# A Mamba stage on one core: three passes of conv output kept, the residual add moved, and the causal mask split between an exponent's picking matmul and a VectorE product

**Profiler page.** The page is one execution under the profiler, slowest core; times in us unless marked ns, Lnnn a source line. Parts: engine busy times, 40 slices in busy tenths (PEclk is TensorE's granted clock), DMA queues, the critical chain, the costliest instruction groups (busy, mean ns, idle before and its releaser), DMA issues. The chain is left out here.

```text
span 2473.8 us, 38842 instructions
## 1 busy us (share of the span) xinstructions
PE 1799.8 (73%) x11118; PEld 1477.4 (60%) x11183; DVE 1356.9 (55%) x3442; ACT 825.6 (33%) x1791; POOL 993.0 (40%) x1144
## 2 busy tenths in 40 slices
PE   3989644888888888888967898337774689447773
PEld 3568631677767777677754687326764266336663
DVE  4444374767766777767544444663344544753335
ACT  1322112444444445444412222114332333123331
POOL 2026441455555555555520165125553100135552
PEclk9999855999999999999968999568887677568987
DMA  5001120000000000000040011401112000301113
GB/s 183 0 14 41 48 51 0 1 1 1 1 1 1 1 1 1 1 1 1 1 149 0 10 39 35 145 14 38 39 37 92 1 0 0 111 20 38 38 36 121
DMA packets 60844, 81.39 MB, mean 33 GB/s; under 512 B 24720, under 2 KB 30896, under 8 KB 60720
## 3 DMA queue, kind: packets, MB, share of 16 engines
q1 hardware_dynamic: 46640, 51.01, 6.6%
q0 software_dynamic: 14080, 28.86, 4.2%
HBM read 54.93 MB, written 24.90 MB: 32 GB/s over the span
## 5 line engine op out<-in xcount | busy, mean ns | idle before, releaser
L650 POOL DMA_INDIRECT rows_in<-xn_rows,slot_token x220 | 221.5, 1007 | 462.0 <-SPq L643 396.1
L696 PE MATMUL ps<-w,inner_slot 128*128 x1760 | 265.8, 298 | 96.6 <-DVE y L787 66.0
L656 POOL DMA_INDIRECT y_rows<-y,slot_row x220 | 226.2, 1028 | 252.0 <-DVE y L787 140.3
L684 PE MATMUL ps<-gT,w_slot 128*128 128x128 f32 x1760 | 269.1, 302 | 53.4 <-ACT gT L718 46.3
L696 PEld LDWEIGHTS ps<-w,inner_slot 128*128 128x128 f32 x1760 | 237.0, 209 | 113.9 <-issue 113.5
L684 PEld LDWEIGHTS ps<-gT,w_slot 128*128 128x128 f32 x1760 | 244.5, 215 | 65.4 <-issue 44.4
L1426 DVE SCALAR_TENSOR_TENSOR cv<-ps,cw,cv 128x1021 f32<-128x1021 f32 (+2 forms) x192 | 244.9, 1275 | 11.9 <-ACT cv L1364 11.5
L764 DVE TENSOR_TENSOR hb<-ps,b 128x512 f32<-128x512 f32 x142 | 98.2, 692 | 278.0 <-PE ps L684 151.9
L1525 POOL TENSOR_TENSOR y<-t,sz 128x256 f32<-128x256 f32 x128 | 115.7, 904 | 306.4 <-DVE t L1462 306.4
L1503 POOL TENSOR_TENSOR xbc<-th,cv 128x1024 f32<-128x1024 f32 x64 | 151.0, 2360 | 67.7 <-DVE th L1431 67.7
L1269 PE MATMUL ps<-xnT,win 128*128 128x512 f32 x256 | 131.0, 637 | 25.5 <-DVE cv L1426 20.9
(11 more groups left out here) (246 smaller groups left out, 4187.3 us busy)
## 6 DMA issues: line engine op xcount, KB each, us to landing
w<-in_L_ffn_W SPq DMA_DIRECT2D x6, 2048.0 KB, 10.6
back<-y_rows SPq DMA_DIRECT2D x48, 256.0 KB, 5.4
xn_rows<-xn SPq DMA_DIRECT2D x32, 256.0 KB, 4.4
rows_in<-xn_rows,slot_token POOLq DMA_INDIRECT x220
y_rows<-y,slot_row POOLq DMA_INDIRECT x220
out_x<-x SPq DMA_DIRECT2D x8, 256.0 KB, 3.1
win<-in_L_attn_in_w SPq DMA_DIRECT2D x1, 1544.0 KB, 9.5
b<-in_L_ffn_b SPq DMA_DIRECT2D x2, 512.0 KB, 10.6
```

The costliest lines, as they stand in the source:

```text
L650: nc.gpsimd.indirect_dma_start(k.rows_in[:, q, :], None, k.xn_rows[:, :], bass.IndirectOffsetOnAxis(ap=k.slot_token[:, s:s + 1], axis=0)). ...
L656: nc.gpsimd.indirect_dma_start(kept, bass.IndirectOffsetOnAxis(ap=k.slot_row[:, s:s + 1], axis=0), k.y[:, s % RING, :], None).then_inc(sto ...
L684: ins = nc.tensor.matmul(h1[:, u, b * P:(b + 1) * P], w[:, b * P:(b + 1) * P], k.gT[:, r, :], start=True, stop=True)
L696: ins = nc.tensor.matmul(py[:, q % 2, :], k.inner_slot[:, q % RING, b * P:(b + 1) * P], w_dn[:, ds(e * (FB * D) + b * D, D)], start=(b == ...
```

**Old kernel.**

| what | us |
|---|---|
| time, median of 3 | 2481.39 (2480.21 to 2484.63) |
| the profiled execution's own time; its span | 2475.83; 2473.8 |
| PE / DVE / ACT / POOL busy, whole span | 1799.8 / 1356.9 / 825.6 / 993.0 |
| first and last start of M (L1443) | 438.8 and 1240.3 |
| stretch 800 to 900: PE / DVE / ACT / POOL busy | 87.09 / 70.51 / 49.35 / 56.90 |
| granted TensorE clock in that stretch, share of full | 0.97 |

**Task.**

```python
xBC = sum((xp[:, k:k + T, :] * conv_w[:, k] for k in range(D_CONV))) + conv_b
xBC = jax.nn.silu(xBC)
...
L = jnp.exp(_segsum(a))        # -inf above the diagonal: later tokens are masked
Yd = jnp.einsum('bcln,bcsn,bhcls,bcshp->bclhp', Cm, Bm, L, xdt)
...
y = y * jax.nn.silu(z)
y = y * jax.lax.rsqrt(jnp.mean(y * y, -1, keepdims=True) + 1e-05) * norm_w
return y @ out_w
```

**Modification.** Three things. (1) The conv output of a pass goes into one of three buffers (the third lies over `k.xn`) instead of two; pieces start 13 steps ahead of unit 0 instead of 11, and the silu waits for the y of three passes back. (2) VectorE's residual add of a unit moves from the start of the step after its output matmul to the same step, behind `summed`. (3) The `future` matmul goes: 32 spare rows of the transposed parts are constants, one for each four tokens, against which `pickQ` holds -1e30, which masks whole groups of four tokens; within a group of four the mask is a new VectorE product of CB with the triangle, `past`, from which M is then made (with the exponential cut at 3e38). TensorE's CB of the next unit waits for that product and no longer for M.

```diff
@@ mamba_scalars @@
+            do(G.memset(parts[:, :, QUADS:], 1.0))
+            do(G.affine_select(out=parts[:, :, QUADS:], in_=parts[:, :, QUADS:], compare_op=ALU.is_ge, fill=0.0, base=0,
+                               pattern=[[0, NT], [-4, P - QUADS]], channel_multiplier=1))
+            do(G.affine_select(out=parts[:, :, QUADS:], in_=parts[:, :, QUADS:], compare_op=ALU.is_ge, fill=0.0, base=3,
+                               pattern=[[0, NT], [4, P - QUADS]], channel_multiplier=-1))
+            do(G.affine_select(out=m.pickQ[:, :, :].rearrange("p e (h l) -> p (e h) l", h=MH),
+                               in_=m.pickQ[:, :, :].rearrange("p e (h l) -> p (e h) l", h=MH), compare_op=ALU.is_ge,
+                               fill=-1e30, base=4 * QUADS, pattern=[[0, MEH], [1, P]], channel_multiplier=-4))
...
-            do(V.memset(parts[:, :, :], 0.0))
...
-            pe.wait_ge(consts.sem, consts.at(2))
+            pe.wait_ge(consts.sem, consts.at(7))
@@ mamba_units @@
-    PIECE = 11
+    PIECE = 13
+    LARGE = 3e38
...
+    third = k.xn[:, :, :].rearrange("p (b j) d -> p b (j d)", b=NB)
+
+    def channels(pas, blk):
+
+        return third[:, blk, :] if pas % 3 == 2 else xbc[:, pas % 3, blk, :]
...
-                wait(pe, b["M"], u)
-                inc(nc.tensor.matmul(bankCB, xbc[:, pas % 2, 2, cols], xbc[:, pas % 2, 3, cols], start=True, stop=True),
+                wait(pe, b["masked"], u)
+                inc(nc.tensor.matmul(bankCB, channels(pas, 2)[:, cols], channels(pas, 3)[:, cols], start=True, stop=True),
...
-                nc.tensor.matmul(bankL, m.identb[:, :], m.future[:, :, :].rearrange("p h l -> p (h l)"),
-                                 start=True, stop=False, skip_group_check=True)
-                nc.tensor.matmul(bankL, rows, m.pickQ[:, e, :], start=False, stop=False, skip_group_check=True)
+                nc.tensor.matmul(bankL, rows, m.pickQ[:, e, :], start=True, stop=False, skip_group_check=True)
...
+            def mask(u):
+                wait(dve, b["cb"], u + 1)
+                wait(dve, b["XB"], u + 1)
+                wait(dve, b["M"], u)
+                inc(V.tensor_tensor(past[:, :], bankCB, m.tri[:, :], ALU.mult), b["masked"])
+
             def matrices(u):
+
                 r = u % 2
                 wait(dve, b["L"], u + 1)
-                wait(dve, b["cb"], u + 1)
+                wait(dve, b["masked"], u + 1)
                 wait(dve, b["y"], u - 1)
-                inc(V.tensor_tensor(heads(M[:, r, :]), heads(L[:, r, :]), bcast(bankCB, 1, MH), ALU.mult), b["M"])
+                inc(V.scalar_tensor_tensor(heads(M[:, r, :]), heads(L[:, r, :]), LARGE, bcast(past[:, :], 1, MH),
+                                           ALU.min, ALU.mult), b["M"])
...
             for t in steps:
-                if ok(t - CLOSE - 1):
-                    add(t - CLOSE - 1)
                 if piece_of(t, 2) is not None:
                     tap(piece_of(t, 2), 2)
                 if ok(t + ZLEAD):
                     gate(t + ZLEAD)
                 if ok(t + OPEN):
+                    mask(t + OPEN)
                     matrices(t + OPEN)
...
                 if ok(t):
                     summed(t)
+                if ok(t - CLOSE):
+                    add(t - CLOSE)
                 if piece_of(t, 1) is not None:
                     tap(piece_of(t, 1), 1)
...
-                if pas >= 2:
-                    wait(pool, b["y"], (pas - 1) * NJ)
-                inc(G.tensor_tensor(xbc[:, pas % 2, blk, :], th[:, :], cv[:, n % 2, :], ALU.mult), a["silu"])
+                wait(pool, b["y"], (pas - 2) * NJ)
+                inc(G.tensor_tensor(channels(pas, blk), th[:, :], cv[:, n % 2, :], ALU.mult), a["silu"])
```

More of the change, by code:

```diff
@@ L1018, in mamba @@
         m.tri, m.identb = S("tri", [P, P]), S("identb", [P, P], BF16)
-        m.future = S("future", [P, MH, P], BF16)
         m.pickA, m.pickQ = S("pickA", [P, MEH, P], BF16), S("pickQ", [P, ME, MH * P], BF16)
@@ L1052, in mamba_scalars @@
     N = NT * MEH
+    QUADS = 6 * MEH
     v, av, u, dt, z0 = (S(n, [P, N]) for n in ("v", "av", "u", "dt", "z0"))
@@ L1071, in _ @@
             do(G.tensor_copy(m.identb[:, :], k.ident[:, :]))
-            do(G.memset(m.future[:, :, :], 0.0))
-            do(G.affine_select(out=m.future[:, :, :], in_=m.future[:, :, :], compare_op=ALU.is_ge, fill=-1e30,
-                               base=0, pattern=[[0, MH], [1, P]], channel_multiplier=-1))
             do(G.memset(m.pickA[:, :, :], 0.0))
             do(G.memset(m.pickQ[:, :, :], 0.0))
+            do(G.memset(parts[:, :, QUADS:], 1.0))
[6 more added lines that the diff above has]
+                               fill=-1e30, base=4 * QUADS, pattern=[[0, MEH], [1, P]], channel_multiplier=-4))
             for part in range(3):
@@ L1153, in _ @@
             k.scalar_steps = do.n
-            dve.wait_ge(consts.sem, consts.at(12))
+            dve.wait_ge(consts.sem, consts.at(14))
         @block.scalar
@@ L1199, in mamba_scalars @@
     own.close(k.scalar_steps)
-    consts.close(12)
+    consts.close(14)
     to_act.close(4)
@@ L1223, in mamba_units @@
     t1, t2, y2, yT, sq = S("t1", [P, ZW]), S("t2", [P, 2, ZW]), S("y2", [P, 8, ZW]), S("yT", [P, 2, ZW]), S("sq", [P, ZW])
+    past = S("past", [P, P])
     ss, rs, gain = S("ss", [P, 2, GRP]), S("rs", [P, 2, GRP]), S("gain", [P, 2, GRP])
@@ L1227, in mamba_units @@
     a = {n: k.counter(f"piece_{n}") for n in names}
-    names = ("z", "z_tanh", "z_gate", "x_turned", "cb", "exponent", "XB", "L", "M", "Xw", "y", "s", "carried", "state",
+    names = ("z", "z_tanh", "z_gate", "x_turned", "cb", "exponent", "XB", "masked", "L", "M", "Xw", "y", "s", "carried", "state",
              "t2", "y2", "squared", "yT_turned", "yT", "out", "added")
@@ L1255, in piece_of @@
         return n if first % 2 == 0 and 0 <= n < NP * NB else None
-    steps = range(-PIECE, NU + CLOSE + 2)
+    steps = range(-PIECE, NU + CLOSE + 1)
     ok = lambda u: 0 <= u < NU
@@ L1286, in open_unit @@
                 wait(pe, b["XB"], u)
-                wait(pe, b["M"], u)
-                inc(nc.tensor.matmul(bankCB, xbc[:, pas % 2, 2, cols], xbc[:, pas % 2, 3, cols], start=True, stop=True),
+                wait(pe, b["masked"], u)
+                inc(nc.tensor.matmul(bankCB, channels(pas, 2)[:, cols], channels(pas, 3)[:, cols], start=True, stop=True),
                     b["cb"])
                 for blk in range(3):
-                    ins = nc.tensor.transpose(bankX[:, blk * P:(blk + 1) * P], xbc[:, pas % 2, blk, cols], k.ident[:, :])
+                    ins = nc.tensor.transpose(bankX[:, blk * P:(blk + 1) * P], channels(pas, blk)[:, cols], k.ident[:, :])
                 inc(ins, b["x_turned"])
@@ L1310, in mix_unit @@
                 wait(pe, b["t2"], u)
-                nc.tensor.matmul(bankY[:, ZW:2 * ZW], xbc[:, pas % 2, 3, cols], state[:, e, :], start=True, stop=True)
+                nc.tensor.matmul(bankY[:, ZW:2 * ZW], channels(pas, 3)[:, cols], state[:, e, :], start=True, stop=True)
                 for h in range(MH):
@@ L1315, in mix_unit @@
                         blk = h // 2
-                        nc.tensor.matmul(bankY[:, blk * P:(blk + 1) * P], xbc[:, pas % 2, blk, cols],
+                        nc.tensor.matmul(bankY[:, blk * P:(blk + 1) * P], channels(pas, blk)[:, cols],
                                          m.diagD[:, e * 2 + blk, :], start=True, stop=False, skip_group_check=True)
```

**After the run.** The kernel now needs 5.0% less time.

The changed kernel takes 2354.98 us (median of 10, 2349.27 to 2359.96) against 2480.18 us (10 runs) before: ratio 0.9501, interval 0.9483 to 0.9519. By the ratio that is 124 us of 2480, or 5%, faster. The profiled spans are 2350.9 and 2473.8 us.

What follows compares the result with a forecast made beforehand. The prediction took TensorE (87 of 100 us busy) as the bound of the Mamba units stage, VectorE not. Gains of at most 123 us, less 20 given back and 7 lost, made -96 us, or 2385 us, range 2352 to 2425.

Steps and rivals of the forecast that it cites:

- at most 123 us: Mamba units stage: most that the two TensorE waits (about 54 and 41 us) and the future matmul (28 us) could gain.
- TensorE is the fullest engine with VectorE behind it; its idle time has two causes.: Mamba units stage: TensorE busy 87 of 100 us, VectorE 70.5; idle causes, 500 to 1200 us: silu 47.3, add 35.7 us.
- The heads of passes: First unit of each pass: TensorE's 3.6 us wait for GpSimd's last silu piece vanishes, 15 times, about 54 us gained.
- one more piece ahead of the first unit: Before unit 0, where pieces come 9.6 us apart: one more piece runs ahead, about 7 us lost.
- The wait for the add: Transposes of y2 on TensorE: their wait for VectorE's late add goes, 36 us in 700, about 41 in the stage.
- The matmul that masked later tokens: TensorE in each unit: dropping the future matmul saves 0.22 us, 128 times, 28 us.
- The 20: Pairs of units: TensorE work falls to 10.5 us, VectorE needs about 10, some waits reappear; 20 us given back, an estimate.
- the mask product: VectorE in each unit: a 128x128 operation from PSUM, 0.34 us, 128 times, 44 us, partly in M's wait for L.
- Slower, if the waits of add and mask hold VectorE 0.9 us in each unit, 115 us back.: VectorE in each unit: add waits for output matmuls, mask for XB; 115 us returned, about 2494 us; slower given 0.03.

**Why the prediction came out right, and which terms were off.**

The forecast was 2385 us in a range of 2352 to 2425, faster with 0.94; 2355 us was measured, 124 us faster where 96 were forecast. It named both waits that went; its sizes for them were 28 us too small together, and the gains came to more than its "at most 123 us". The main cause is that TensorE no longer stands still: the third buffer with its earlier start removed the wait at the head of each pass, and the moved add the wait in each pair of units. With the third buffer alone the kernel took 2402 us where the kernel before took 2468 on the same chip (ratio 0.9751, 62 us of 2480); with the moved add as well, and the old mask, it took 2351 us there (ratio 0.9534, 54 us more); the mask made the rest, 8 us (the changed kernel's 2355 us stands against 2480 on its chip, ratio 0.9501). What the third buffer and the earlier start are worth one without the other wasn't run. TensorE was busy 436 of 500 us before and 491 after.

Below, a pair is two units of 128 tokens, in which one piece of conv output is made; the changed kernel and its variants repeat from pair to pair.

**"TensorE is the fullest engine with VectorE behind it; its idle time has two causes."** Right. Without the third buffer the changed kernel loses 79 us, with the add at its old place 75 us.

**The heads of passes: the first unit of a pass waits for GpSimd's last silu, 3.6 us for each of 15 passes, 54 us, less 7 for one more piece ahead of the first unit.** The mechanism was right, the term of 54 us was too small. A pair took 12.95 us on average before and 11.79 with the third buffer alone, 1.16 more, so taking a head away gained 4 x 1.16 = 4.6 us and not 3.6. The rest is the clock, which the forecast left out, less a hold that a head spares: TensorE stood still from about 1047 to 1050.83 us and ran the next 3.5 us at half the granted clock, the lower of its two levels (1.2 GHz). The kernel before, two stretches, a quiet one and the one behind the head of a pass; then the same work in both, from CB to the new state's matmul.

```profile
1030.00:1050.00 20.00, 16.22 (x111) 13.38 (x111) 15.16 (x27) 9.71 (x22) 12.04 (x15) 1.00 0.00 0
...
1050.80:1054.30 3.50, 3.48 (x15) 2.77 (x16) 0.09 (x1) 1.20 (x3) 1.16 (x2) 0.50 0.02 5
```

```profile
1042.51 0.39 PE L1288 MATMUL ps<-xbc 128*128 128x128 f32 x2
...
1043.94 0.60 PE L1309 MATMUL ps<-Xw,XB 128*128 128x256 f32 x2
...
1050.83 0.80 PE L1288 MATMUL ps<-xbc 128*128 128x128 f32 x2 [3.64 <-POOL xbc L1503]
...
1053.76 1.06 PE L1309 MATMUL ps<-Xw,XB 128*128 128x256 f32 x2
```

That work took 1.43 us at the full clock and 2.93 behind the head, 1.5 us more. With the 3.64 us of idle time it makes 5.1 us. Between 500 and 1100 us there were 11 such waits and 35 holds for the add, 46 in 46 pairs: the pair with a head had no hold for the add, which is worth 1.03 us (below) and which that pair has too once the head is gone. That leaves 4.1 of the 4.6 us; the next matmuls, still at the lower clock until about 1054.3, lose some more.

The clock between 500 and 1000 us was 0.96 before and 1.00 after. The ramp, the pieces made ahead of the first unit, cost 9.4 us more: from the first silu product (403.9 and 402.2 us) to the first unit's product on GpSimd (436.64 and 444.28) it is 32.7 us before and 42.1 after. In all 62 us where I had 47.

**The wait for the add: TensorE's transposes wait for VectorE's residual add of the unit before, 36 us in 700, 41 in the stage.** Right in kind, too small: 54 us behind the third buffer; alone it is worth 39 us (interval 32 to 46), which agrees with 41. Two readings failed. First, the idle time in a row understates a hold: neighbouring matmuls overlap, so idle time begins only at the modelled end of the last one. The kernel before, held and not held:

```profile
1036.21 0.39 PE L1299 MATMUL ps<-rows,pickA 128*128 128x128 bf16 x4
...
1037.46 0.41 PE L1328 MATMUL ps<-ident,y 128*128 128x128 f32 x2 [0.87 <-DVE x L1469]
...
1043.49 0.39 PE L1299 MATMUL ps<-rows,pickA 128*128 128x128 bf16 x4
...
1043.71 0.39 PE L1328 MATMUL ps<-ident,y 128*128 128x128 f32 x2
```

From start to start that is 1.25 us held and 0.22 not, so the hold costs 1.03 us where the row says 0.87; the pair fell by 1.05, from 11.79 to 10.74. Second, the two waits are not independent: I counted 42 waits in 700 us in passes with heads, 0.87 us each; without heads there were 51 in 600, and with the new mask 50 of 1.5 us.

**The matmul that masked later tokens: 0.22 us, 128 times, 28 us gained, of which 20 are given back because VectorE needs about 10 us of a pair.** Together 8 us, and 8 were measured (ratio 0.9534 with the old mask, 0.9501 with the new one; the intervals overlap, so the 8 is uncertain). The 20 was not worked out, and that it met the measurement is luck. The reason given was half of it. VectorE was busy 10.3 us of a pair (482.24 of 500 us): the mask product took 0.29 us where 0.34 was forecast, but M took 0.12 us more on average and the 1 + tanh 0.5, for which the forecast had no term. The TensorE work of a pair did fall by 0.43 us, from 10.74 to 10.31, but the pair only to 10.65. Leaving out the product on VectorE alone, with M made from CB in PSUM as before, left the pair at 10.60; placing the add two operations earlier alone left it at 10.70; both together gave 10.31 (ratio 0.9407). So two limits stood side by side. One is VectorE's queue from M, which waits for L, through first tap, new state, decayed product, sum and add to the transposes. The other is what the product brings: the product itself, the longer M, GpSimd's slower products beside it. Which of these holds the pair stays open; with the add moved earlier VectorE was busy 94% and waited 14.0 us of 500 for GpSimd's product that carries the state on. The share of each limit can't be given, because either one alone holds nearly all of it.

The Trainium skill, "TensorE: Matmul & The Clock Gate", section "Wait — 56ns, not 53.3ns?", has 215.7 ns from start to start for 512 columns at the full clock; the trace agrees, 0.22 us from the future matmul to the next.

**Slower, if the waits of add and mask hold VectorE 0.9 us in each unit, 115 us back.** Did not come: all waits of VectorE for the add's matmuls sum to 13.6 us in six of 128 adds, in the drain of the stage, and those ahead of the mask product to 0.5 us. (The time given for it, 2494 us, does not follow from its terms: 2385 and 115 make 2500.) The fear had a real form elsewhere, though: with the add left at its old place the new mask makes the kernel slower, 0.9803 against 0.9751 without it, 13 us. The intervals overlap a little, but the waits agree: TensorE's wait for the add was 75.9 us in 50 pairs with the new mask and 44.1 in 51 with the old one.

**What to carry to other kernels.**

In a pipeline of in-order queues, price a hold from start to start of the instructions around it, not by its idle row, and add what the clock loses behind a long one. Look at what an engine does between the last input it needs and the signal that others wait for: the order of four short VectorE operations was worth 0.29 us a pair in the kernel without the mask product, two thirds of what the saved matmuls freed, and nothing that can be told from noise with the product in. Before taking work off the fullest engine, list the next two limits; when they stand at the same height, removing one of them shows next to nothing.

**What the runs showed of the hardware.**

VectorE and GpSimd slowed each other in ways that the forecast had no price for. M took 0.675 to 0.690 us in all 128 cases, in the kernel before and with the old mask put back, while it read CB from PSUM. In the changed kernel, with both inputs in SBUF, it took 0.69 to 1.12 us, with one of 2.43. The timeline of the changed kernel where M and GpSimd's product overlap:

```profile
923.04 0.85 DVE L1459 SCALAR_TENSOR_TENSOR M<-L,past 128x512 f32<-128x512 f32 x1
923.29 1.06 POOL L1527 TENSOR_TENSOR Xw<-XB,wst 128x256 f32<-128x256 f32 x1
```

Xw takes 0.61 us alone. The 1 + tanh (128x1024, one SBUF input) takes 0.686 us when it starts ahead of GpSimd's gating product, which then takes 1.11, and 1.18 us when it starts behind it, which then takes 0.73: the later one pays. In the kernel before it always came first; in the changed one, between 500 and 1000 us, always second. The move of the add alone does that: with nothing else changed its median is 1.18 us. With the add two places earlier in the changed kernel it came first again, and took 0.685 us in all 47 cases between 500 and 1000 us. The Trainium skill, "GPSIMD Engine Reference", section "1. Specifications", says that VectorE's and GpSimd's SBUF interfaces are shared and names instructions with two SBUF inputs and those in a two-port mode as the ones that contend; the trace agrees for M, at up to 0.43 us apiece. The 1 + tanh has one SBUF input, and no row shows in which mode it runs.
